# The alternating row and column sums of the last attention: ten instead of twelve heads of the first tile on TensorE, the other two on VectorE

### What does this kernel compute?

```python
def _sot(q):                                  # q: batch, head, token, 16
    qn = q / (norm(q, axis=-1) + 1e-08)
    C = 1.0 - einsum('bhnd,bhmd->bhnm', qn, qn)
    C = where(eye, DIAG_VAL, C)
    log_K = -C / OT_REG
    log_v = zeros(...)
    for _ in range(SINKHORN_ITERS):           # 10
        log_u = log_marg - logsumexp(log_K + log_v[..., None, :], axis=-1)
        log_v = log_marg - logsumexp(log_K + log_u[..., :, None], axis=-2)
    z = exp(log_u[..., :, None] + log_K + log_v[..., None, :])
    z = z / max(z, axis=(-2, -1), keepdims=True)
    return where(eye, 1.0, z)
...
attn = softmax(_sot(q) * scale, axis=-1)      # 12 heads
out = einsum('bhnm,bhmd->bhnd', attn, v)
```

### What was edited?

The first ten heads of the first tile stay on TensorE, so that a step has 40 matmuls in place of 48. Heads ten and eleven of the first tile go to VectorE, which treats them together with the twelve of the second tile: the spread, the product and the sum are over 14 x 32 columns in place of 12 x 32. The number of steps and the order of the work in a step stay.

```diff
+ON_PE = 10
+
 def scale_kernel(k, mem, K, Z, eye):
...
-    one = [P, HEADS, 32]
+    one = [P, pairs - ON_PE, 32]
...
-    own = slice(HEADS, 2 * HEADS)
+    own = slice(ON_PE, pairs)
...
             for n in range(STEPS):
                 src, _ = ends(n)
                 pe.wait_ge(scaled.sem, scaled.after(n + 1))
-                for h in range(HEADS):
+                for h in range(ON_PE):
                     for b in range(P // 32):
                         rows = slice(32 * b, 32 * b + 32)
                         last = pe.matmul(ps[rows, 0, h:h + 1], K[rows, 0, h, :], src[rows, h:h + 1], start=True, stop=True)
...
-                dve.reciprocal(dst[:, 0:HEADS], ps[:, 0, 0:HEADS]).then_inc(scaled.sem, 1)
+                dve.reciprocal(dst[:, 0:ON_PE], ps[:, 0, 0:ON_PE]).then_inc(scaled.sem, 1)
...
                 along_rows(spread[:, own, :], src[:, own])
-                link(dve.tensor_tensor(product[:, :, :], K[:, 1, :, :], spread[:, own, :], ALU.mult))
+                link(dve.tensor_tensor(product[:, :, :], rows3(K)[:, own, :], spread[:, own, :], ALU.mult))
                 link(dve.tensor_reduce(dst[:, own], product[:, :, :], AX.X, ALU.add))
                 link(dve.reciprocal(dst[:, own], dst[:, own]))
```

### What does the profiler show before the change?

The page is one execution under the profiler, slowest core; times in us unless marked ns, Lnnn a source line. Parts: engine busy times, 40 slices in busy tenths (PEclk is TensorE's granted clock), DMA queues, the critical chain, the costliest instruction groups (busy, mean ns, idle before and its releaser), DMA issues. The chain is left out here.

```text
span 1123.3 us, 27380 instructions; the slowest of 8 cores (1109.1 to 1123.3 us)
## 1 busy us (share of the span) xinstructions
PE 865.8 (77%) x11156; PEld 720.8 (64%) x11156; DVE 671.9 (60%) x1859; ACT 432.4 (38%) x1046; POOL 289.2 (26%) x314
## 2 busy tenths in 40 slices
PE   6477977508999788886897899866687999955448
PEld 2345767508999456575785789856466888835437
DVE  3657875532433378673696599938468952137753
ACT  2336873202222045464474655433165433230021
POOL 1243442150000576544212343303202320000000
PEclk9669998658999889899895999979598998965559
DMA  8351001433000218100000000000100006000000
GB/s 230 82 176 55 3 4 34 146 103 96 22 22 20 60 55 266 57 3 1 1 2 1 2 3 3 2 1 1 71 1 1 1 1 211 1 1 4 4 1 8
DMA packets 24082, 49.19 MB, mean 44 GB/s; under 512 B 7553, under 2 KB 19062, under 8 KB 23030
## 3 DMA queue, kind: packets, MB, share of 16 engines
q1 hardware_dynamic: 22422, 44.30, 12.8%
q0 software_dynamic: 1536, 3.15, 0.9%
HBM read 40.36 MB, written 7.08 MB: 42 GB/s over the span
## 5 line engine op out<-in xcount | busy, mean ns | idle before, releaser
L611 PE MATMUL psum<-f_xt_slot,f_slot_w 128*128 128x128 f32 x552 | 67.7, 281 | 0.0
L611 PEld LDWEIGHTS psum<-f_xt_slot,f_slot_w 128*128 128x128 f32 x552 | 65.7, 198 | 0.5 <-ACT f_xt_slot L642 0.5
L677 DVE TENSOR_TENSOR f_y<-psum,f0b_w 128x192 f32<-128x192 f32 x23 | 8.2, 358 | 68.0 <-PE psum L623 68.0
L623 PE MATMUL psum<-f_slot_w,f_hidden 128*128 128x192 f32 x276 | 48.5, 326 | 0.0
L1252 POOL DMA_INDIRECT taken_rows<-routed_y,token_row x16 | 16.2, 1012 | 125.1 <-POOLq L571 122.2
L1303 PE MATMUL psum<-a_w,a_xt 128*128 128x384 f32 (+1 forms) x128 | 41.7, 477 | 4.6 <-issue 3.6
L623 PEld LDWEIGHTS psum<-f_slot_w,f_hidden 128*128 128x128 f32 x276 | 44.4, 190 | 0.0
L356 PE MATMUL psum<-f_xt,f_w 128*128 128x256 f32 x168 | 43.5, 410 | 1.1 <-PEq L3018 0.6
L857 DVE BATCH_NORM_STATS2 bn_stats<-residual 128x6 f32<-128x192 f32 x100 | 35.9, 359 | 8.4 <-POOL residual L1259 2.9
L653 ACT ACTIVATE f_hidden<-psum 128x384 f32<-128x384 f32 x46 | 22.6, 492 | 44.7 <-PE psum L611 44.7
L664 DVE COPY f_slot_w<-f0a_w 128x1536 f32 x23 | 21.8, 953 | 27.9 <-PE psum L611 27.2
(11 more groups left out here) (534 smaller groups left out, 2494.6 us busy)
## 6 DMA issues: line engine op xcount, KB each, us to landing
f0a_w<-in_f0a_w SPq DMA_DIRECT2D x1, 6144.0 KB, 22.6
f0b_w<-in_f0b_w SPq DMA_DIRECT2D x1, 5376.0 KB, 18.2
f_w<-in_f_w SPq DMA_DIRECT2D x1, 4096.0 KB, 17.7
tok_x<-in_tok_x SPq DMA_DIRECT2D x4, 896.0 KB, 12.0
routed_x<-tok_zeros SPq DMA_DIRECT2D x1, 2208.0 KB, 18.7
routed_y<-f_y SPq DMA_DIRECT2D x23, 96.0 KB, 1.6
a_xt<-in_f2late_w SPq DMA_DIRECT2D x1, 1920.0 KB, 7.4
a_w<-in_a_w SPq DMA_DIRECT2D x3, 576.0 KB, 4.8
```

Source lines behind the costliest of these rows:

```text
L611: last = pe.matmul(ps[:, 2 + 2 * (s % 2) + f // HALF, f % HALF * P:(f % HALF + 1) * P], w1s[:, s % RING, c, f * P:(f + 1) * P], XT[:, s % ...
L623: last = pe.matmul(ps[:, 6 + s % 2, 0:D], hid[:, s % 2, f * P:(f + 1) * P], w2s[:, s % RING, f, :], start=(f == 0), stop=(f == NF - 1))
```

### How fast was the old version?

| | |
|---|---|
| time, median of 3 runs | 1120.95 us (1120.18 to 1122.77) |
| profiled execution | 1125.09 us; span of its slowest core, core 1: 1123.3 us |
| spans of the 8 cores | 1109.1 to 1123.3 us |
| busy in the whole span | PE 865.8, PEld 720.8, DVE 671.9, ACT 432.4, POOL 289.2 us |
| scaling loop, first matmul to end of the last reciprocal | 1008.69 to 1061.88, 53.2 us |
| granted TensorE clock in the loop | 0.50 |
| DMA from 1008 to 1062 | 15 packets, 0.24 MB, all in the two instruction queues |
| idle time of VectorE in the loop, ended by TensorE's sums | 11.6 us in 12 waits |

### Faster or slower?

Run time went down by 0.54%.

The changed kernel took 1115.79 us (median of 14 runs) against 1122.47 us for the kernel before in the same series (14 runs). The ratio is 0.9946, with a 95% interval of 0.9928 to 0.9965: 6.1 us faster, between 3.9 and 8.1 us. The ratio is that of the means without one run of the changed kernel (1148.27 us), in which the four cores of one die ran at a lower clock. Timed again in another series it gave 0.9936 (0.9913 to 0.9960).

A forecast was written before the change was run, and what follows sets the result against it. The prediction took the supply of TensorE's instructions to bound the loop. VectorE's 45.0 us plus 0.4 and 0.6 us gave a 46.0 us loop, 7.2 us less, so 1120.95 us became 1113.7 us, range 1111.5 to 1117.0 us.

The forecast's parts named there:

- The loop is paced by TensorE's instructions, 64 matmuls every 3.72 us: Scaling loop: TensorE's stops end at even distances, so 912 matmuls take 53.1 us and the remaining 760 take 44.2 us.
- It is the supply of instructions: Scaling loop: bound by delivery of TensorE's instructions, not its arithmetic or VectorE; a stop of 0.40 to 1.53 us every 128 records.
- VectorE's step grows to 2.37 us, 45.0 us for 19: VectorE in the loop: 64 more columns in three operations add 0.23 us to a step of 2.14 us.
- The two bounds nearly meet, 0.4 us for stops that fall badly: Loop: TensorE's 44.2 us and VectorE's 45.0 us lie close, so 0.4 us is added for badly falling stops.
- 0.6 us more in the last step, where GpSimd's product slows VectorE's: Last loop step: GpSimd's product slows VectorE's, which TensorE's lateness partly hid before; 0.6 us added.
- The loop then takes 46.0 us: Whole loop after the change: 46.0 us in place of 53.2 us.
- 7.2 us less, 1113.7 us: Whole kernel: the loop's 7.2 us all lie on the path, taking 1120.95 us to 1113.7 us.
- The strongest way to the other side: Loop: each stop keeps its own length, VectorE's waits shrink only to 9.7 us, kernel 1123.4 us; slower by over 0.2%: 0.03.

### Why was the prediction right?

The main cause: TensorE got through its 32x32 matmuls only at an even pace of 64 in about 3.7 us, though it needs 1.95 us for them when nothing stops it, and this pace, not VectorE's work, set the length of the loop. Eight matmuls fewer in each step took the loop from 52.5 to 45.9 us, where VectorE's own work sets it. That the pace comes from the delivery of instructions is the reading that fits best; it is not isolated.

- **"The loop is paced by TensorE's instructions, 64 matmuls every 3.72 us": right for the pace.** Over all eight cores of the kernel before, stops that follow each other by one block end 3.71 us apart on average, all 76 of them between 3.47 and 4.02 us, wherever in a step they fall. With 912 matmuls (14.25 blocks) the loop took 52.5 and 51.8 us in two profiles. With the 48 matmuls of a step put back under the longer step of VectorE it took 52.0 us and the kernel as long as before (1.0009, 0.9984 to 1.0034). With 768 matmuls and VectorE's work as before it took 44.5 us. All four are 3.64 to 3.71 us a block. The granted clock was 0.50 (1.2 GHz) in the loop; what the pace is at the other level no run showed.

- **"It is the supply of instructions": borne out by what goes together, not isolated.** TensorE does 64 matmuls in 1.95 us when nothing stops it (estimated from a burst of 48, 1.46 us). It stops after exactly 128 matmul records while the profile shows nothing that it waits for, and the instruction queue q8 moved one packet of 16 KB for each block: 14 in the loop before, 12 after, 10 with 32 matmuls a step. In this last kernel TensorE never stopped and came to a new block only every 5.1 us, and the packets came 5.1 us apart too, 0.8 us behind each such point (median over the eight cores). So a packet is fetched when TensorE enters a block, and the 3.7 us run from there until it can enter the next one; they are not the beat of a supply that runs by itself. The Trainium skill, page "Advanced Engine Details and Errata", section "ISA Cache", says that a line of the instruction cache is 16 KB and holds 256 instructions. The trace agrees with both figures: 128 matmul records with their 128 weight loads are 256 instructions, and a packet is 16 KB. A run with empty instructions did not lengthen the fetched stream, and one with 24 columns in each matmul lengthened the burst by 2% only, so that a limit in TensorE's own work on a block is not excluded by an experiment.

- **"VectorE's step grows to 2.37 us, 45.0 us for 19": right within 0.4 us.** It was 2.345 us, 44.6 us for 19, with almost no waits (0.03 us on average, against 10.8 us before). With 16 heads on VectorE the loop took 49.7 us, without any wait for TensorE: two more heads cost 0.2 us a step again, and nothing was won by taking them off TensorE.

- **"The two bounds nearly meet, 0.4 us for stops that fall badly": too much by 0.4 us.** By the old pace 760 matmuls (11.9 blocks) would need 44.2 us. TensorE's 1.1 us to spare in each step took up nearly all of the unevenness.

- **"0.6 us more in the last step, where GpSimd's product slows VectorE's": the right place, but half the size.** On core 1 the last step took 3.22 us from spread to spread instead of 2.345, 0.88 us more; another 0.28 us passed before it, at a small write (a memset) that GpSimd waits for. With 0.1 us in the first step the ends cost 1.3 us. The timeline of the last step in the changed kernel (start us, busy us), GpSimd's product first:

```profile
1053.70 1.48 POOL L1989 TENSOR_TENSOR a_ku<-a_kernel,a_u_scale 128x768 f32<-128x768 f32 x1 [128.95 <-DVE a_top L1965]
```

```profile
1053.65 0.65 DVE L1940 STREAM_TRANSPOSE a_spread<-a_u_scale 128x448 f32<-128x448 f32 x1
1054.33 1.32 DVE L1952 TENSOR_TENSOR a_product<-a_kernel,a_spread 128x448 f32<-128x448 f32 x1
1055.69 0.62 DVE L1953 TENSOR_REDUCE a_v_scale<-a_product 128x14 f32<-128x448 f32 x1
...
1056.87 0.98 DVE L1940 STREAM_TRANSPOSE a_spread<-a_v_scale 128x768 f32<-128x768 f32 x1
```

  The product takes 1.32 us in place of 0.62 while GpSimd makes its own of 1.48 us. The Trainium skill, page "SBUF — State Buffer", section "SBUF: two separate sides", says that VectorE with two operands in SBUF and a GpSimd operation that reads SBUF take turns on a shared pair of ports, each for a whole instruction. The trace agrees in the main: only the operation with two such operands doubled, while the spread beside the same GpSimd product took 0.65 us, as it did in the first step without one. The product ended 0.47 us after GpSimd's, a little less than the 0.62 us that it takes alone.

- **"The loop then takes 46.0 us": 45.9 us measured, partly by luck.** The terms were 45.0 + 0.4 + 0.6 us and the runs showed 44.6 + 0 + 1.3 us: the first two were 0.8 us too high together, the last one 0.7 us too low.

- **"7.2 us less, 1113.7 us": about 1 us too much.** The sum was made with the loop of core 1, 53.2 us, where the mean of the cores was 52.5 us; on the mean the loop lost 6.7 us in the first pair of profiles and 5.9 us in the second. The kernel lost 6.1 us (3.9 to 8.1).

- **The strongest way to the other side, stops with a length of their own, was wrong.** It gave 1123.4 us. In the kernel with the matmuls put back VectorE's waits shrank from 10.8 to 6.5 us while its work grew by about 4 us: the stops end at their pace, and what VectorE does in the meantime comes free.

### What carries over to other kernels?

Where an engine runs very many small instructions, look at the times at which its idle gaps marked "issue" *end*, and at the instructions between them, not at the lengths of the gaps. Even distances alone are not enough: earlier in this kernel, around 570 to 590 us on core 1, gaps marked "issue" end 3.36 us apart as well, but with 38 to 41 matmul records between them and always before the same line, which is only the period of that stage. In the scaling loop it was always 128 records, wherever in a step that fell. Such a pace for the stream makes the other engine's work free up to it: compare instructions x pace with the other engine's busy time, and move work until the two meet. Here 40 matmuls a step (44.2 against 44.6 us) was near that point: with eight fewer, and two more heads on VectorE, the loop took 3.8 us more, with the eight put back 6.1 us more. Steps of one head were not tried.

### What did the runs show of the hardware that was not expected?

- The instruction packet moves well before the stop ends. In the kernel before, packets moved at about 1014.1, 1017.7 and 1021.5 us, 1.1 to 1.6 us after the stops that ended at 1012.51, 1016.53 and 1020.27 us, and the next stop ended 2.4 to 2.8 us after the packet. What passes in this time no run showed.

- The stretch behind the loop, which no kernel here changed, took from 59.0 us on some cores to 61.5 us on others. It goes with whether TensorE's clock rises some 20 us behind the loop: in the 72 core traces of all nine profiles, the 47 with a mean granted clock of 0.85 or more from 20 to 24 us behind it took 58.9 to 59.9 us, the 25 with 0.50 there took 60.6 to 61.5 us. The rows are from the two first profiles, core 1, the same work in both (window, length, busy us and count of PE, PEld, DVE, ACT, POOL, granted clock, DMA share, GB/s), first before and then after the change:

```profile
1081.92:1083.92 2.00, 1.40 (x14) 0.59 (x6) 0.11 (x1) 0.48 (x1) 0.00 (x0) 0.50 0.00 0
1083.92:1085.92 2.00, 2.00 (x7) 1.78 (x6) 0.00 (x0) 0.00 (x0) 0.00 (x0) 0.50 0.00 0
```

```profile
1076.87:1078.87 2.00, 1.39 (x17) 0.90 (x10) 0.12 (x1) 0.48 (x1) 0.00 (x0) 1.00 0.00 0
1078.87:1080.87 2.00, 0.69 (x5) 0.40 (x3) 0.90 (x3) 0.04 (x1) 0.00 (x0) 0.84 0.00 0
```

  At 0.50 (1.2 GHz) TensorE is still at work in the second window for all of its 2 us; at 1.00 and 0.84 (2.4 GHz for most of the time) it is done in 0.69 us. On the mean of the cores the stretch took 60.2 and 59.6 us in two profiles of the kernel before, 59.1 and 59.7 us in two of the changed one, and 61.4 us in the one of the kernel with eight heads on TensorE, which hid part of what its loop had gained. Since the same kernel showed both lengths, I count this as scatter of about 1 us, and read the effect of a change from its own stretch. It may not be chance alone: all eight cores of the kernel with eight heads missed the rise, and 21 of 24 had it in the three profiles with the changed kernel's step (one of them with the empty instructions). With one profile of the eight-head kernel this stays open.
